# Layer norms, first gating and 12 hidden products of the second FFN inside the last two scan pairs

### What is the reference?

```python
def ffn(x):                                  # x: (4, 512, 128)
    xt = x.reshape(2048, 128)
    gates = entmax_bisect(xt @ Wr + br)      # alpha 1.5, 8 experts
    gates = where(gates > 1e-9, gates, 0)
    h = relu(einsum('td,edf->etf', xt, W1) + b1)
    y = einsum('etf,efd->etd', h, W2) + b2   # F = 512
    return einsum('etd,te->td', y, gates)

def block(x):                                # one scan layer, 256 channels, 16 states
    xb, z = split(x @ in_w.T)
    xb = silu(causal_conv4(xb) + cb)
    delta, B, C = split(xb @ xp_w.T)
    delta = softplus(delta @ dt_w.T + dt_b)
    v[t] = 0.6 * v[t-1] + delta * B * xb
    h[t] = exp(-delta * exp(a_log)) * h[t-1] + v[t]
    return ((h . C + dp * xb) * silu(z)) @ out_w.T

x = x + 0.5 * ffn(layernorm(x))
r = layernorm(x)
for i in range(2):
    r = r + block(rmsnorm(r) * norm_w[i])    # the scan works on the normed x
x = x + r
x = x + 0.5 * ffn(layernorm(x))
```

### What was edited?

The second FFN's beginning is moved into the scan. The layer norms of batches 0 and 1 are made from the end of the last pair but one, that of batch 2 behind the last scan. In the last pair, TensorE makes the logits of batch 0 and, one in each unit, the first 12 hidden products of batch 0 (experts 0 to 2); ScalarE adds the bias and writes the 12 results into buffers of the scan that are free by then. VectorE makes the gating of batch 0 between its scans; the gates are transposed behind the last unit. Behind the scans TensorE makes the W2 products of the three experts around the out product. The second FFN then begins at its hidden product 12 and makes the gating of batch 1 and, after it, that of batches 2 and 3. Weights are loaded earlier and in other pieces, and the banks of the FFN and the buffers of the gating are shared by the stages.

```diff
+EARLY = 12
+GATE_STEPS = 6
...
             def hidden_bank(q):
-                return q % 3 if q < S1 else q % 4
+                return (q % 3 if first_ffn else (1, 2, 5)[q % 3]) if q < S1 else q % 4
 
             def y_bank(ge):
-                return (4, 5, 3)[ge % 3] if ge < E else 4 + ge % 2
+                if ge >= E:
+                    return 4 + ge % 2
+                return (4, 5, 3)[ge % 3] if first_ffn else (4, 3, 0, 4, 3, 0, 4, 5)[ge]
...
+                            if not first_ffn and c == 0 and 2 <= e < 6:
+                                load_w(1, e + 2)
...
-                    logits(ps_logit0, 0, TT)
-                    for q in range(QS + LAG):
+                        logits(ps_logit0, 0, TT)
+                    else:
+                        logits(ps_logit1, TT, 2 * TT)
+                        mean(3)
+                    for q in range(q0, QS + LAG):
                         if q < QS:
                             hidden_product(q)
                         if first_ffn and q == 0:
                             variance(1)
-                        if q == 1:
+                        if first_ffn and q == 1:
                             mean(3)
                         if first_ffn and q == 2:
                             variance(2)
-                        if q == 4:
+                        if q == (4 if first_ffn else 17):
                             variance(3)
-                        if q == 8:
-                            if first_ffn:
-                                pe.wait_ge(s_ident, 32)
+                        if first_ffn and q == 8:
+                            pe.wait_ge(s_ident, 32)
                             gate_transposes(0)
                             pe.wait_ge(s_gtc, 1)
                             logits(ps_logits, TT, G)
+                        if not first_ffn and q == 21:
+                            logits(ps_logits23, 2 * TT, G)
                         for c in range(1, NB):
-                            if q == c * S1 - 4:
+                            if q == (c * S1 - 4 if first_ffn or c > 1 else 24):
                                 gate_transposes(c)
-                        if q >= LAG:
+                        if q >= q0 + LAG:
                             expert_product(q - LAG)
...
-                        if 10 <= q < 10 + 2 * E:
-                            split_high((q - 10) // 2, (q - 10) % 2)
+                        at = 10 if first_ffn else EARLY + LAG
+                        if at <= q < at + 2 * E:
+                            split_high((q - at) // 2, (q - at) % 2)
...
+                    def beside_second_batch(k):
+                        if k == 1:
+                            centre(3)
+                        if k == 2:
+                            split_high(1)
+                        if k == 3:
+                            combine(0)
+                        if k == 4:
+                            normalise(3)
+                        if k == 5:
+                            combine(1)
+                        if k == 6:
+                            split_low(1)
+
+                    def beside_last_batches(k):
+                        if k in (0, 3):
+                            split_high(2 + k // 3)
+                        if k in (1, 5):
+                            split_low(2 + k // 5)
+                        if k in (2, 4, 6):
+                            combine(2 + k // 2)
+
+                    if first_ffn:
+                        entmax(0, TT, ps_logit0, 1, other_batches)
+                        entmax(TT, G, ps_logits, 2, first_experts)
+                        combine(1)
+                        combine(2)
+                    else:
+                        entmax(TT, 2 * TT, ps_logit1, 2, beside_second_batch)
+                        combine(2)
+                        entmax(2 * TT, G, ps_logits23, 3, beside_last_batches)
...
-            second_x = (sz[0][:, 0, :], sz[0][:, 1, :], sz[0][:, 0, :])
+            second_sq = (xb[2][:, 0, :], xb[2][:, 1, :], x[:, 0, :])
+            second_bank = (front[0], front[1], ps[:, 2, :])
+            kept = decay[:, 0, :, :, :, :].rearrange("p e c n t -> p (e c n t)")
+            early = [line[:, :], xb[2][:, 0, :], xb[2][:, 1, :], sh.u0[:, 0, :], sh.u0[:, 1, :], sz[0][:, 0, :], sz[0][:, 1, :]]
+            early += [kept[:, j * L:(j + 1) * L] for j in range(EARLY - len(early))]
...
+                            if c == 4 and i + 2 == PAIRS:
+                                sp.wait_ge(s_yg, i * ET)
+                                sp.dma_start(xb[2], dram["x_scratch"][:, 0:2, :]).then_inc(s_xd[0], 16)
+                                sp.wait_ge(s_in, PAIRS * ET)
+                                sp.dma_start(sh.w[:, 0, 0:4 * FT, :], dram["w1"][:, 0:4 * FT, :]).then_inc(sh.s_w2[0], 16)
                             if c == 4 and i + 1 == PAIRS:
                                 sp.wait_ge(s_yg, i * ET)
-                                sp.dma_start(x[:, 0:2, :], dram["x_scratch"][:, 0:2, :]).then_inc(s_xd, 16)
-                                sp.dma_start(xb[2], dram["x_scratch"][:, 2:4, :]).then_inc(s_xd, 16)
+                                sp.dma_start(x[:, 0:2, :], dram["x_scratch"][:, 2:4, :]).then_inc(s_xd[1], 16)
+                            if c == 5 and i + 1 == PAIRS:
+                                sp.wait_ge(s_da, (2 * PAIRS) * ET * NS)
+                                sp.dma_start(sh.w[:, 1, 0:4 * FT, :], dram["w2"][:, 0:4 * FT, :]).then_inc(sh.s_w2[1], 16)
+                                sp.dma_start(sh.w[:, 0, 4 * FT:S1, :], dram["w1"][:, 4 * FT:S1, :]).then_inc(sh.s_w2[2], 16)
                         if i + 1 < PAIRS:
                             for c in range(CBR):
                                 spread_c(i + 1, c)
-                    sp.wait_ge(s_scan, (PAIRS - 1) * UN + UN // 2 + 2)
-                    for e in range(E):
-                        for m in range(2 if e < 4 else 1):
-                            at = slice(e * FT, (e + 1) * FT)
-                            sp.dma_start(sh.w[:, m, at, :], dram[f"w{m + 1}"][:, at, :]).then_inc(sh.s_w2[m if e == 0 else 1 + e.bit_length()], 16)
+                    sp.wait_ge(sh.s_gtc, 1)
+                    sp.dma_start(dram["g_scratch"][0, :, :], sh.gts[:, 0, :]).then_inc(sh.s_gst, 16)
...
+                    def first_logits():
+                        pe.wait_ge(s_n2, 1)
+                        for t in range(TT):
+                            mm = pe.matmul(ps_logit0[:, t, :], xn[:, 0, t * 128:(t + 1) * 128], wr[:, :], start=True, stop=True)
+                        mm.then_inc(sh.s_log, 1)
+
+                    def first_gate_transposes():
+                        pe.wait_ge(sh.s_gates, 1)
+                        pe.wait_ge(sh.s_act, EARLY - 1)
+                        for t in range(TT):
+                            mm = pe.transpose(ps_gT[:, t * 128:(t + 1) * 128], gates[:, t, :], ident[:, :])
+                        mm.then_inc(sh.s_gt, 1)
+
+                    def early_hidden(q):
+                        if q == 0:
+                            pe.wait_ge(sh.s_w2[0], 16)
+                            pe.wait_ge(s_n2, 2)
+                        elif q == 1:
+                            pe.wait_ge(sh.s_xs, 1)
+                        else:
+                            pe.wait_ge(sh.s_act, q - 1)
+                        pe.matmul(early_bank(q), sh.w[:, 0, q, :], xn[:, 0, :], start=True, stop=True).then_inc(sh.s_mm1, 1)
+
+                    def early_expert(e):
+                        if e == 0:
+                            pe.wait_ge(sh.s_w2[1], 16)
+                            pe.wait_ge(s_su, PAIRS * NC)
+                        elif e == 1:
+                            pe.wait_ge(s_scan, PAIRS * UN)
+                        for f in range(FT):
+                            q = e * FT + f
+                            pe.wait_ge(sh.s_act, q + 1)
+                            pe.matmul(ps[:, early_y[e], :], sh.w[:, 1, q, :], early[q], start=(f == 0), stop=(f == FT - 1)).then_inc(sh.s_mm2, 1)
...
-                            if not more and k in (11, 12):
-                                second_mean(k - 11)
-                            if not more and k in (14, 15):
-                                second_variance(k - 14)
+                            if more and not further and k in (12, 14):
+                                second_mean(k // 2 - 6)
+                            if more and not further and k == 15:
+                                second_variance(0)
+                            if not more and k == 1:
+                                second_variance(1)
+                            if not more and k == 2:
+                                first_logits()
+                            if not more and 3 <= k < 3 + EARLY:
+                                early_hidden(k - 3)
+                            if not more and k == 15:
+                                first_gate_transposes()
```

(151 more changed lines are left out.)

85 lines of the change are left out of this document (42 added, 43 removed).

### What did one profiled run look like?

How to read it: one execution, slowest core, us unless ns; L and a number is a source line. 1 busy time by engine, 2 the same in 40 slices (tenths; PEclk the granted TensorE clock), 3 DMA queues, 4 the chain that set the end, 5 groups by cost and what they waited for, 6 DMA issues and landing times. The chain is left out here.

```text
span 996.0 us, 11187 instructions
## 1 busy us (share of the span) xinstructions
PE 940.9 (94%) x3088; PEld 526.5 (53%) x3088; DVE 735.9 (74%) x986; ACT 765.8 (77%) x1625; POOL 616.7 (62%) x566
## 2 busy tenths in 40 slices
PE   7999999987899999999999999999999599999998
PEld 3447778763344454454443544435334244688886
DVE  5715555554578999999999999999989765345454
ACT  5458888868978897988979879887652246699996
POOL 0163444531667889888898888888889306444443
PEclk9999999998879899899899898997779799999999
DMA  6211131101111112211211111122224030202020
GB/s 217 86 38 48 36 142 54 54 18 75 41 45 63 57 54 83 66 63 64 65 64 64 64 64 65 64 64 76 75 85 162 32 119 6 86 1 96 25 83 11
DMA packets 28126, 66.61 MB, mean 67 GB/s; under 512 B 4928, under 2 KB 5184, under 8 KB 27936
## 3 DMA queue, kind: packets, MB, share of 16 engines
q1 hardware_dynamic: 28064, 65.89, 19.5%
HBM read 63.39 MB, written 2.49 MB: 66 GB/s over the span
## 5 line engine op out<-in xcount | busy, mean ns | idle before, releaser
L1512 DVE TENSOR_TENSOR_SCAN h<-decay,ps_m 128x1024 f32<-128x1024 f32 x128 | 292.5, 2285 | 15.5 <-PE ps_m L1011 9.7
L1011 PE MATMUL ps_m<-g,su 80*128 80x512 f32 x512 | 272.6, 658 | 18.8 <-DVE h L1512 8.1
L1337 POOL TENSOR_TENSOR hc_for_vector<-h,cb 128x1024 f32<-128x1024 f32 x96 | 229.9, 2395 | 28.9 <-DVE w L1427 15.0
L574 POOL TENSOR_TENSOR hidden_low_f<-hidden_f,hidden_high_f 128x512 fp32r<-128x512 f32 x96 | 124.0, 1291 | 159.3 <-ACT hidden_f L523 159.3
L1196 ACT ACTIVATE decay<-w,aneg 128x256 f32<-128x256 f32 x512 | 211.8, 494 | 2.6 <-DVE w L1418 1.8
L1011 PEld LDWEIGHTS ps_m<-g,su 80*128 80x128 f32 x512 | 100.2, 206 | 150.9 <-issue 128.1
L696 DVE TENSOR_TENSOR hidden_low_f<-ps_f,hidden_high_f 128x512 fp32r<-128x512 f32 x96 | 66.3, 691 | 123.1 <-ACT ps_f L520 117.6
L1308 POOL TENSOR_TENSOR g<-xn 64x512 f32<-64x512 f32 (+1 forms) x128 | 108.5, 849 | 32.8 <-DVE xn L1471 23.8
L568 POOL TENSOR_TENSOR w_low_f<-w,w_high_f 128x512 fp32r<-128x512 f32 x32 | 39.5, 1290 | 92.6 <-DVE gates_f L661 92.6
L1337 POOL TENSOR_TENSOR hc_for_pe<-h,cb 128x1024 f32<-128x1024 f32 x32 | 75.3, 2354 | 16.7 <-PE ps_m L1023 7.7
L522 ACT ACTIVATE hidden_high_f<-ps_f,b 128x512 fp32r<-128x512 f32 x96 | 66.4, 692 | 22.2 <-PE ps_f L401 14.5
(11 more groups left out here) (206 smaller groups left out, 1655.7 us busy)
## 6 DMA issues: line engine op xcount, KB each, us to landing
cb<-c_scratch SPq DMA_DIRECT2D x64, 512.0 KB, 3.6
gates_spread_f<-g_scratch SPq DMA_DIRECT2D x64, 256.0 KB, 4.6
w<-in_w SPq DMA_DIRECT2D x32, 256.0 KB, 6.2
x_res<-in_x SPq DMA_DIRECT2D x4, 256.0 KB, 3.6
x_scratch<-x_res SPq DMA_DIRECT2D x4, 256.0 KB, 4.5
w<-in_conv_w SPq DMA_DIRECT2D x1, 1024.0 KB, 8.5
out_x<-a SPq DMA_DIRECT2D x4, 256.0 KB, 4.4
w<-in_w_in SPq DMA_DIRECT2D x1, 674.0 KB, 9.5
```

The lines of the kernel that those rows point to most:

```text
L574: pool.tensor_tensor(hl[:, q % RING, :], hf[:, q % RING, :], hh[:, q % RING, :].bitcast(F32), ALU.subtract)\
L1011: mm = pe.matmul(ps[:, 2 * et + b, :], su[c % 2][:, et * 128:(et + 1) * 128], g[c % 2][:, b * NS // 2:(b + 1) * NS // 2, :], start=True, s ...
L1337: pool.tensor_tensor(out, h[un % HR][:, :, :], cb[:, q % CBR, :, :], ALU.mult).then_inc(s_hc, 1)
L1512: dve.tensor_tensor_scan(h[un % HR][:, :, :].rearrange("p n t -> p (n t)"), decay[:, half, et, ch, :, :].rearrange("p n t -> p (n t)"), ps ...
```

### What were the times without the change?

| | us |
|---|---|
| median of 3 runs | 1009.88 |
| lowest, highest | 997.4, 1025.17 |
| profiled execution, its own time | 997.81 |
| its span | 996.0 |
| TensorE busy | 940.9 (94%) |
| VectorE busy | 735.9 (74%) |
| ScalarE busy | 765.8 (77%) |
| GpSimd busy | 616.7 (62%) |
| last scan ends | 780.88 |
| first work of the second FFN | 795.47 |

### What happened to the run time?

The edit cost 3.3% of the run time.

The change made the kernel slower: median 1036.23 us (1028.53 to 1043.4, 4 runs) beside 1007.88 us before (4 runs), a ratio of 1.033, 95% interval 1.027 to 1.040. The forecast was 995 us.

What follows compares the result with a forecast made beforehand. VectorE was taken to bound the kernel up to the handover, TensorE the second FFN; 997.8 - 24 + 12 + 3 = 989 us for the profiled execution, with the likeliest time put at 995 us, range 978 to 1010.

Steps and rivals of the forecast that it cites:

- a gating round: First gating, between VectorE's scans in the last pair: about 1.4 us a round, about 10.4 us with six rounds and the rest.
- The FFN gained 8.6 us, not 24: Second FFN: 24 products leave (20.6 us), plus 3 to 4 us for first logits, transposes and waits; 24 us less.
- TensorE's without a gap: Second FFN behind the handover: TensorE was taken to set its time, with no idle gaps.
- VectorE's added work in the two pairs: Last two pairs: gating about 10.4 us and two normalisations of about 0.7 us; VectorE's scan ends about 12 us later.
- The tail behind the last scan: Handover: comes some 3 us later after the last scan, 8 W2 products standing behind the out product.
- fill the handover: Behind the last scan: 12 W2 products fill TensorE's idle time, which was half of the time there.
- The strongest way to the other side: Last pair: gating makes TensorE wait, clock falls to 0.50, 20 us on top, near 1015 us; slower by over 2%: 0.09.
- two additions of x: Additions and centrings move from the last pair to the one before, which is as full; no separate cost was given.

### Why was the prediction wrong?

**The main cause: VectorE's small gating instructions were held up by GpSimd.** The forecast took a gating round at 1.4 us, 10.4 us in all, from a stretch of the second FFN in which GpSimd was idle, and put it into a pair in which GpSimd was busy for 5.78 of 6 us. That was the step that failed. In the last pair a two-input instruction that begins while GpSimd multiplies ends only when that multiplication does, which takes 2.4 us: the step on 128x4 numbers took 1.07 us in the mean where it had taken 0.16, and the gating lost 15.7 us so. VectorE's busy time in the pair grew from 56.8 to 76.9 us, and the pair from 62.8 to 83.1. With the gating's two-input instructions, additions and clips replaced by one-input reductions of the same size and number (the threshold is not iterated then), VectorE was busy 61.1 us and the last pair fell to 66.4 us, or to 69.3 in the kernel that also frees a gating in the FFN, where the clock ran as in the change's trace. The Trainium skill, "SBUF — State Buffer", section "Who interferes with whom", states the rule: "A DVE instruction with two SBUF inputs contends with a GpSimd instruction that reads SBUF", and a `tensor_reduce` never does on this chip. The trace agrees: 1068 ns for two inputs, 220 for the reduction of 64 numbers beside the same multiplications.

**The FFN gained 8.6 us, not 24.** The 24 products left it (0.86 us each, 20.6 us), but TensorE did not keep the time. Its batch 0 had been the time in which GpSimd split the weights, after all gating. With batch 0 shorter by 24 products the splits (20 us) run beside the gating of batches 2 and 3 and hold it up, by about 7 us in its two-input instructions and 4 us in its one-input additions and clips (480 ns for a clip that takes 195 beside an idle GpSimd); the gated sums come late, and TensorE waits 5.6 and 3.3 us for them, then runs at the lower clock (0.61 in one stretch of 6 us). With that gating made of one-input reductions as well, the FFN took 180.3 us, a gain of 20.2 us. Starting the splits later instead did not help: the gating was free, but TensorE waited 12.6 us for the low parts that queue behind the splits, and the FFN took 195.3 us. The forecast said that the FFN is TensorE's without a gap; it was, but only while the others' work fitted behind 64 products of batch 0.

**With both hold-ups gone the kernel took 0.9995 of the time before** (0.994 to 1.005), against 1.033 with them, or about 1.025 by the change's two fastest runs. (It is a probe: it iterates no threshold for batches 0, 2 and 3.) What they are worth shows in the profiled executions of these two kernels, which agree in their first seven pairs within 3 us: 13.8 us of the last pair (83.1 to 69.3) and 11.6 us of the FFN (191.9 to 180.3), 25.4 us beside the 24.7 us between their spans. The stages that the change touches came out 20.7 us longer than before where the forecast had them 9 us shorter, so the two hold-ups are 25.4 of 29.7 us of the miss.

**What was right, and what was off by little.** VectorE's added work in the two pairs was forecast at 12 us; without the hold-up in the gating the two pairs took 137.0 us instead of 126.5, 10.5 more (136.7 us with only the gating of the last pair freed). The tail behind the last scan grew by 5.0 us, not 3. The W2 products did fill the handover (TensorE busy 4.72 of 6 us, formerly 2.83). Even so, without hold-ups the sum is -20.2 + 10.5 + 5.1, about -5 us, and not -9: work moved from a stage that TensorE sets into one that VectorE sets gives most of its gain back. The forecast of 995 us does not follow from its own sum either: 989 us for the profiled execution and a median 12 us above it make 1001.

**The strongest way to the other side was named for a wrong reason.** It had TensorE's clock fall to 0.50 behind the gating and 20 us on top; the last pair did get 20.3 us longer and the clock did fall (0.50 from 764 to 770 us). But with both gatings made of reductions TensorE's 6.1 us wait and the 12 us at 0.50 behind it were still there, and the pair was 13.8 us shorter; with the wait taken away and the gating left, it was 3.4 us shorter, and the pair before it 2.6 longer. The low clock was there, and the 20 us came from VectorE's busy time. What the clock may cost can be read once: the same last pair, with 61.1 us of VectorE work, took 66.4 us at a mean granted clock of 0.95 and 69.3 us at 0.88.

**What stays open.** The forecast moved two additions of x into the pair before the last at no cost. They took 0.71 and 2.58 us in the change's trace, where that pair lasted 67.7 us, and 2.72 us each with the gating of the last pair freed, where it lasted 70.3; an unhindered one took 0.68 us before. No run freed them alone. Nor did one separate the one-input additions and clips from the two-input instructions: both were replaced together.

### What carries over to other kernels?

A duration belongs to the stretch where it was measured: before moving small VectorE instructions beside a busy GpSimd, count those with two SBUF inputs and price each at up to the length of one GpSimd instruction. One input alone does not spare an instruction: here reductions and reciprocals kept their time, while an addition or clip (TENSOR_SCALAR) took up to 1.2 us instead of 0.2 beside the splits. When work is taken out of a stage, look at what other engines did in the shadow of that time, here the weights' splits and the queue behind them, for that becomes the next wait.

### What was not expected of the hardware?

The same instructions in the same order, pairs 1 to 6, took 399 to 403 us or 421 to 424 us, and TensorE's granted clock fell to its lower level in different places: in the fourth pair the clock stood at 0.50 for 12 us, beginning 28 us after the first scan, in the change's trace, and for 4 us, beginning 16 us after it, in that of before (0.88 and 0.77 in the 4 us on either side). The 24 us between the two are over 2% of a whole run; what decides between the two courses no run shows. And a reduction over an axis of length one is a copy that GpSimd did not hold up: 157 ns for 128x4, 181 ns for 128x32, beside multiplications that held a two-input instruction for up to 2.2 us.
